# A mixture-of-experts stage: 256-token blocks with the first weight held in the array, against 128-token blocks with the tokens held

## The diff under test

A block has 256 slots, so 70 blocks replace 132. The first product holds a 128 by 128 piece of W1 in the array and streams 256 tokens, so that `mid` comes out with the hidden units on the partitions, as the second product needs it; the transposes of `mid` go. W1 is split in the first turns of the first half, two experts at a time, by ScalarE and GpSimd, written to `w1s` in DRAM, and read back for every block into one of four buffers (`stage`). W2 stays on chip, and is loaded and split behind the first half as before. The blocks are no longer interleaved two and two: TensorE does the first product of a block, the rows of the next, then the second product. Each block has two indirect adds of 128 rows.

```diff
+BLOCK = 256
+HALVES = BLOCK // 128
+SLOTS = TOKENS + BLOCK
+BLOCKS = (2 * TOKENS + E * (BLOCK - 1)) // BLOCK
...
+    w1s = nc.dram_tensor("w1s", (E, 128, 4 * F), F32, kind="Internal").ap()
...
+            w2_s = sb(ctx, "w2_s", [128, E, FC * 2 * C], R32)
+            w2_v = w2_s[:, :, :].rearrange("p e (c k d) -> p (e c) k d", k=2, d=C)
+            stage = [sb(ctx, f"stage{n}", [128, 4, F], R32) for n in range(4)]
+            xb = [sb(ctx, f"xb{n}", [128, HALVES, ROWLEN + CB]) for n in range(4)]
+            midt_hi, midt_lo = (sb(ctx, n, [128, FC, BLOCK], R32) for n in ("midt_hi", "midt_lo"))
+            yb = [sb(ctx, f"yb{n}", [128, HALVES, C]) for n in range(2)]
+            y_lo = sb(ctx, "y_lo", [128, HALVES, C])
+            b2_rows = sb(ctx, "b2_rows", [2, E, C], R32)
...
-            XT, MID, MT, Y = 0, (1, 2), (3, 4), 5
+            XT, MID, Y = 0, (1, 2, 3), (4, 5)
+            PAIR = FC // len(MID)
...
+                    def fetch_w1(e):
+                        n = e % 2
+                        wait(sp, w1_lo, 2 * (e - 1))
+                        sp.dma_start(w1_raws[n][:, 0, :], w1a[:, e, :]).then_inc(w1_raw[n], 16)
+                        sp.dma_start(w1_raws[n][:, 1, :], w1b[:, e, :]).then_inc(w1_raw[n], 16)
+                    def keep_w1(e):
+                        n = e % 2
+                        sp.wait_ge(w1_hi, e + 1)
+                        sp.wait_ge(w1_lo, 2 * (e + 1))
+                        sp.dma_start(w1s[e, :, 0:3 * F], w1_rows[n][:, 0:3, :]).then_inc(w1_out[n], 16)
+                        sp.dma_start(w1s[e, 0:CB, 3 * F:4 * F], w1_rows[n][0:CB, 3, :]).then_inc(w1_out[n], 16)
...
+                    def fetch_stage(j, n):
+                        i = n * UN + j
+                        e = sp.value_load(expert_of[0:1, bass.ds(i, 1)], min_val=0, max_val=E - 1)
+                        wait(sp, b_mid, len(MID) * (i - 3))
+                        sp.sem_inc(passed, 1)
+                        rows = w1s[bass.ds(e, 1), :, :].rearrange("o p (k f) -> p (o k) f", k=4)
+                        sp.dma_start(stage[j][:, 0:3, :].bitcast(F32), rows[:, 0:3, :]).then_inc(stage_in[j], 16)
+                        sp.dma_start(stage[j][0:CB + 2, 3, :].bitcast(F32), rows[0:CB + 2, 3, :]).then_inc(stage_in[j], 16)
+                    def fetch_rows(j, n):
+                        i = n * UN + j
+                        wait(sp, e_y, HALVES * (i - 3))
+                        wait(sp, id_set, i - 3)
+                        first = sp.value_load(slot_of[0:1, bass.ds(i, 1)], min_val=0, max_val=SPARE)
+                        rows = slots[bass.ds(first, BLOCK), :].rearrange("(q p) c -> p q c", p=128)
+                        sp.dma_start(xb[j][:, :, 0:ROWLEN], rows).then_inc(block_in[j], 16)
+                        sp.dma_start(xb[j][:, :, ROWLEN:ROWLEN + CB], rows[:, :, HEAD + CA:ROWLEN]).then_inc(block_in[j], 16)
...
                     def turn_in(j, n):
                         i = n * UN + j
-                        pe.wait_ge(e_dup, i + 1)
+                        pe.wait_ge(block_in[j], 32 * (n + 1))
                         wait(pe, e_hi, i)
                         wait(pe, e_lo, i)
...
+                        for q in range(HALVES):
+                            pe.transpose(ps[:, XT, q * 128:(q + 1) * 128], xb[j][:, q, HEAD:HEAD + CA], ident[:, :])
+                            mm = pe.transpose(ps[:, XT, BLOCK + q * 128:BLOCK + (q + 1) * 128],
+                                              xb[j][:, q, HEAD + CA:ROWLEN + CB], ident[:, :])
+                        mm.then_inc(b_xt, 1)
+                    def up(j, n):
                         i = n * UN + j
-                        xh, xl = x_hi[j % 2], x_lo[j % 2]
                         pe.wait_ge(e_hi, i + 1)
                         pe.wait_ge(e_lo, i + 1)
-                        for half in range(2):
-                            wait(pe, (e_mid0, e_mid1)[half], i)
-                            dst, cols = ps[:, MID[half], 0:F // 2], slice(half * F // 2, (half + 1) * F // 2)
-                            for k, (x_part, w_part) in enumerate((
-                                    (xh[:, 0:128], w1a_hi), (xh[:, 0:128], w1a_lo), (xh[:, 128:256], w1b_hl),
-                                    (xl[:, 0:128], w1a_hi), (xl[0:CB + 2, 128:256], w1b_hb[0:CB + 2, :, :]))):
-                                mm = pe.matmul(dst, x_part, w_part[:, bass.ds(e, 1), cols], start=(k == 0), stop=(k == 4))
+                        pe.wait_ge(stage_in[j], 32 * (n + 1))
+                        wait(pe, e_tlo, len(MID) * i)
+                        own, rest = slice(0, BLOCK), slice(BLOCK, 2 * BLOCK)
+                        for p, b in enumerate(MID):
+                            for m in range(PAIR):
+                                c = p * PAIR + m
+                                cols = slice(c * 128, (c + 1) * 128)
+                                dst = ps[:, b, m * BLOCK:(m + 1) * BLOCK]
+                                for k, (w_part, x_part) in enumerate((
+                                        (stage[j][:, 0, cols], x_hi[:, own]), (stage[j][:, 1, cols], x_hi[:, own]),
+                                        (stage[j][:, 2, cols], x_hi[:, rest]), (stage[j][:, 0, cols], x_lo[:, own]),
+                                        (stage[j][0:CB + 2, 3, cols], x_lo[0:CB + 2, rest]))):
+                                    mm = pe.matmul(dst, w_part, x_part, start=(k == 0), stop=(k == 4))
                             mm.then_inc(b_mid, 1)
-                    def turn_mid(j, n):
+                    def down(j, n, e):
                         i = n * UN + j
...
+                        wait(pe, e_y, HALVES * i)
+                        for p in range(len(MID)):
+                            pe.wait_ge(e_thi, len(MID) * i + p + 1)
+                            for c in range(p * PAIR, (p + 1) * PAIR):
+                                for q in range(HALVES):
+                                    pe.matmul(ps[:, Y[q], 0:2 * C], midt_hi[:, c, q * 128:(q + 1) * 128],
+                                              w2_s[:, bass.ds(e, 1), c * 2 * C:(c + 1) * 2 * C], start=(c == 0), stop=False)
+                        for q in range(HALVES):
+                            main = ps[:, Y[q], C:2 * C]
+                            for c in range(FC):
+                                if q == 0 and c % PAIR == 0:
+                                    pe.wait_ge(e_tlo, len(MID) * i + c // PAIR + 1)
+                                pe.matmul(main, midt_lo[:, c, q * 128:(q + 1) * 128],
+                                          w2_s[:, bass.ds(e, 1), c * 2 * C + C:(c + 1) * 2 * C], start=False, stop=False)
+                            pe.matmul(main, ones_b2[:, :], b2_rows[:, bass.ds(e, 1), :], start=False, stop=True).then_inc(b_y, 1)
+                    def turn(j, n):
                         i = n * UN + j
...
+                        e = pe.value_load(expert_of[0:1, bass.ds(i, 1)], min_val=0, max_val=E - 1)
+                        up(j, n)
+                        if there(i + 1):
+                            turn_in((j + 1) % UN, n + (j + 1) // UN)
+                        down(j, n, e)
                     pe.wait_ge(tables, TABLE_STEPS)
-                    pe.wait_ge(consts_set, CONSTS + 4)
-                    pe.wait_ge(w1b_set, 2)
                     turn_in(0, 0)
                     pe.wait_ge(bias_in, 16 * 4)
...
+                    pe.wait_ge(hi_set, 2)
+                    pe.wait_ge(lo_set, 2)
+                    each_block(pe, turn)
...
+                        if early(i, -2):
+                            split_w1(0)
+                            split_w1(1)
+                        if early(i, -1):
+                            split_w1(4)
+                        if early(i, 0):
+                            split_w1(7)
...
+                    def split_w1(e):
+                        n = e % 2
+                        act.wait_ge(w1_raw[n], 32 * (e // 2 + 1))
+                        wait(act, w1_out[n], 32 * (e // 2))
+                        packed = w1_rows[n].bitcast(R32)
+                        act.activation(packed[:, 0, :], w1_raws[n][:, 0, :], ACT.Copy)
+                        act.activation(packed[:, 3, :], w1_raws[n][:, 1, :], ACT.Copy)
+                        act.activation(packed[0:CB, 2, :], w1_raws[n][0:CB, 1, :], ACT.Copy).then_inc(w1_hi, 1)
...
+                        act.wait_ge(b_y, HALVES * i + q + 1)
+                        wait(act, e_y, HALVES * (i - 1) + q + 1)
+                        act.activation(y_lo[:, q, :], ps[:, Y[q], 0:C], ACT.Copy, scale=xb[j][:, q, WEIGHT:WEIGHT + 1]).then_inc(e_cross, 1)
                     def turn(j, n):
                         i = n * UN + j
...
+                        wait(act, b_y, HALVES * i)
+                        for p, b in enumerate(MID):
+                            act.wait_ge(b_mid, len(MID) * i + p + 1)
```

(125 more changed lines are left out.)

224 lines of the change are left out of this document (66 added, 158 removed).

## The program it belongs to

```python
h = relu(x @ Wr1.T + br1); score = h @ Wr2.T + br2
_, idx = top_k(score, 2)
w = softmax(where(mask, score, -inf))        # mask: the two chosen
for e in range(8):                           # D = 192, F = 768
    mid = relu(x @ W1[e].T + b1[e])
    ye = mid @ W2[e].T + b2[e]
    out = out + w[..., e:e + 1] * ye
```

## The kernel as it stood

| what | us |
|---|---|
| three runs | 1290.15, 1293.01, 1298.79 |
| median | 1293.01 |
| span of the profiled execution | 1291.1 |
| PE busy | 1036.6 (80%) |
| VectorE (DVE) busy | 770.6 (60%) |
| ScalarE (ACT) busy | 574.6 (45%) |
| GpSimd (POOL) busy | 534.8 (41%) |
| L878, the indirect add, one | 1.561 for the instruction, 3.5 from issue to landing |
| L812, ACT, 384 columns, one | 0.489 |
| L1236, DVE, 384 columns, one | 0.548 |
| L858, POOL, 1500 columns, one | 3.177 |
| first product of the first block starts (chain of waits) | 669.93 |

### One profiled run, no edit

How to read it: one execution, slowest core, us unless ns; L and a number is a source line. 1 busy time by engine, 2 the same in 40 slices (tenths; PEclk the granted TensorE clock), 3 DMA queues, 4 the chain that set the end, 5 groups by cost and what they waited for, 6 DMA issues and landing times.

```text
span 1291.1 us, 23702 instructions
## 1 busy us (share of the span) xinstructions
PE 1036.6 (80%) x5564; PEld 859.6 (67%) x5565; DVE 770.6 (60%) x1861; ACT 574.6 (45%) x1157; POOL 534.8 (41%) x428
## 2 busy tenths in 40 slices
PE   3886977877778776343229999999999999999996
PEld 2444454535454535141229999999999999999996
DVE  2379997978797976564734544445444454444443
ACT  2365745554454535331414444444444444444442
POOL 0013246372727373847443333333333333433333
PEclk8986978786878777566559999999999999999999
DMA  3000102020303023432112332222222222322232
GB/s 96 13 13 2 35 27 60 21 66 1 86 0 86 0 73 141 129 152 71 52 37 39 45 44 43 43 43 43 43 43 43 43 43 43 45 41 43 44 46 29
DMA packets 73122, 63.45 MB, mean 49 GB/s; under 512 B 24747, under 2 KB 68727, under 8 KB 72439
## 3 DMA queue, kind: packets, MB, share of 16 engines
q0 software_dynamic: 31296, 25.68, 13.5%
q1 hardware_dynamic: 41783, 37.27, 9.8%
HBM read 30.15 MB, written 32.57 MB: 49 GB/s over the span
## 4 chain that ended last, share of the span: by engine, by line
PE 52%; DVE 20%; issue 12%; POOL 7%; DMA 4%; ACT 3%; SPq 1%; DVEq 0%; POOLq 0%; ACTq 0%
PE ps L590 18%; PE ps L614 11%; POOL slots L835 7%; PE ps L600 7%; PE ps L617 6%; DMA slots<-rows_s,posu 3%; DVE mixed_cols L918 3%; PE ps L438 2%; DVE wkv_cols L938 2%; DVE late_cols L975 2%; DVE late_cols L979 2%; DVE st L898 1%; PE ps L574 1%; DVE wkv_cols L945 1%; PE ps L618 1%
## 5 line engine op out<-in xcount | busy, mean ns | idle before, releaser
L878 POOL DMA_INDIRECT out_rows<-yb,ids x132 | 206.1, 1561 | 386.2 <-DMA out_rows<-yb,ids 251.8
L835 POOL DMA_INDIRECT slots<-rows_s,posu x128 | 194.9, 1522 | 168.7 <-issue 168.7
L1221 DVE SCALAR_TENSOR_TENSOR yb<-ps,xb,y_lo 128x192 f32<-128x192 f32 x132 | 55.2, 418 | 307.2 <-ACT y_lo L800 274.4
L812 ACT ACTIVATE midt_hi<-ps 128x384 fp32r<-128x384 f32 x264 | 115.4, 489 | 231.2 <-PE ps L600 231.2
L614 PE MATMUL ps<-w_s,midt_hi 128*128 x792 | 195.5, 355 | 1.5 <-DVE yb L1221 1.5
L438 PE MATMUL ps<-mixed_cols,late_cols 128*128 128x500 f32 x336 | 162.5, 639 | 26.4 <-DVE mixed_cols L930 25.1
L438 PEld LDWEIGHTS ps<-mixed_cols,late_cols 128*128 128x128 f32 x336 | 68.7, 211 | 111.5 <-issue 90.3
L1236 DVE TENSOR_TENSOR midt_lo<-ps,midt_hi 128x384 fp32r<-128x384 f32 x264 | 133.6, 548 | 0.0
L614 PEld LDWEIGHTS ps<-w_s,midt_hi 128*128 128x128 f32 x792 | 125.5, 189 | 3.9 <-issue 2.3
L617 PE MATMUL ps<-w_s,midt_lo 128*128 x792 | 125.5, 267 | 0.0
L617 PEld LDWEIGHTS ps<-w_s,midt_lo 128*128 128x128 f32 x792 | 125.3, 189 | 0.0
(11 more groups left out here) (178 smaller groups left out, 2136.9 us busy)
## 6 DMA issues: line engine op xcount, KB each, us to landing
xb<-slots SPq DMA_DIRECT2D x132, 98.0 KB, 1.9
out_rows<-late_cols SPq DMA_DIRECT2D x8, 750.0 KB
w_s<-in_w SPq DMA_DIRECT2D x4, 1152.0 KB, 8.7
late_cols<-in_x SPq DMA_DIRECT2D x9, 390.6 KB
w1b_hl<-in_w1b SPq DMA_DIRECT2D x4, 768.0 KB, 6.7
w1a_lo<-in_w1a SPq DMA_DIRECT2D x4, 768.0 KB, 11.7
out_rows<-yb,ids POOLq DMA_INDIRECT x132, 3.5
slots<-rows_s,posu POOLq DMA_INDIRECT x128, 4.4
```

The source lines that it names most:

```text
L812: act.activation(midt_hi[:, half * FC // 2:(half + 1) * FC // 2, :], ps[:, MT[half], 0:F // 2].rearrange("p (c m) -> p c m", m=128), ACT.C ...
L835: pool.indirect_dma_start(out=slots, out_offset=bass.IndirectOffsetOnAxis(posu[:, k, g:g + 1], 0), in_=xrow[:, k, g, :], in_offset=None, b ...
L878: pool.indirect_dma_start(out=out, out_offset=bass.IndirectOffsetOnAxis(ids[j % 2][:, 0:1], 0), in_=yb[j % 2][:, :], in_offset=None, bound ...
L1221: dve.scalar_tensor_tensor(yb[j % 2][:, :], ps[:, Y, C:2 * C], xb[j][:, WEIGHT:WEIGHT + 1], y_lo[:, :], ALU.mult, ALU.add).then_inc(e_y, 1)
```

## A guess before measuring

TensorE was taken to set the expert stage's pace: 1293 - 57 (stage) - 10 (earlier start) + 15 (early turns' W1 work) = 1241 us. Predicted 1240 us, range 1213 to 1275.

## On the chip

The kernel now needs 1.0% more time.

The changed kernel took 1307.49 us (median of four, 1302.77 to 1312.51) beside 1294.67 us of the kernel before on the same chip: ratio 1.0102, interval 1.0065 to 1.0138. It is slower by 1%; 1240 us were forecast, 53 less than the 1293 us that the prediction started from. The profiled executions have spans of 1300.9 and 1291.1 us.

The account below looks back on a forecast made before the run.

Parts of the forecast that it names:

- the early turns: First half: loading, splitting and storing W1 adds 22 us of ScalarE copies and 26 of GpSimd subtractions, partly idle time; 15 us lost.
- 30 matmuls of 256 columns: First product of a 256-token block in the expert stage: about 0.13 us each (estimate), 3.9 us per block.
- the twelve of 384 columns: Matmuls of 384 columns in each 256-token expert-stage block: 0.18 us each, 2.2 us per block.
- The traffic of 1.38 MB per block: Expert stage: W1 loads at 172 GB/s, three blocks ahead, hide behind 8 us.
- the twelve matmuls of 192 columns and the two bias matmuls: Expert-stage block: 1.4 us together, with 192-column matmuls priced at 0.103 us each.
- The last turns: Before the expert stage: W1 splits leave VectorE, GpSimd's scatters are no longer slowed, and the stage starts about 10 us earlier.
- Gaps, start and end: Expert stage: 0.15 us of gaps on 7.9 us makes 8.05 us per block, 563 us for 70 blocks.
- The strongest way to slower: Expert stage: weight traffic delays scatter-adds, GpSimd's chain takes 9.2 us per block, 644 us, ending about 1320; slower by over 1%: 0.08.

## Afterwards

### Why the prediction was wrong

The change was forecast to take 53 us off and added about 13. Two steps of the sum failed. Inside a block, the bias matmul was priced like its neighbours, though the change cut it from 68 rows of the array to two: with zero rows put back to 68 and nothing else changed the kernel took 1266.9 us instead of 1307.5. In the early turns, the split of W1 was priced at 15 us by busy time, and it delayed the third turn by 29.1: without it, and with raw weights copied later, the kernel took 1287.0 us.

**What was right.** TensorE does set the pace of the expert stage, and with the first weight held in the array, 30 matmuls of 256 columns take 3.6 us of a block (forecast 3.9), and the twelve of 384 columns 2.2 (as forecast). The traffic of 1.38 MB per block does hide behind TensorE: without it after four blocks the block stayed at 8.34 us, and the kernel took 1300.7 us, so near that the intervals overlap.

**The main cause in the stage: the two bias matmuls were mis-sized.** The prediction gave the twelve matmuls of 192 columns and the two bias matmuls of a block 1.4 us together, by the 0.103 us from start to start seen in the kernel before. They took 2.14. The 192-column price was right (0.107 us where no two-row matmul is near), but the bias matmul had changed its shape unnoticed: 68 rows of the array before, two rows after. With zero rows filled up to 68 and nothing else changed, the block fell from 8.34 to 7.64 us and the kernel from 1307.5 to 1266.9 us, which is faster than the kernel before by 2.2%. In two other pairs of kernels that differ only in this the gain was 49.5 us, the full 70 times 0.70, and 54.5 us, with stops between blocks that were 9.4 us shorter. With the two-row matmuls put side by side, so that the array goes to two rows once per block, half of it came back: 8.00 us per block and 1281.7 us. Seen in the trace, the start after a two-row matmul is 0.28 us away where it is 0.11 after one of 68 rows, and the neighbours lose as much again.
The Trainium skill, in TensorEngine Tiling (Array Packing), section Key Properties, says: "Changing tiling mode (not just tile) drains the TensorE"; its section Tiling Modes has modes for 32 rows. The extra 0.35 us for each two-row matmul among full ones would fit that; that the two rows ran in such a mode is not shown by the records. In the expert stage only 2, 66, 68 and 128 rows were run, and the 66-row matmuls of the first product cost what their 128-row neighbours did (one of each together 0.23 us).

What was left of the stage's gain without the repair is small: a block of before took 4.47 us in full stream (684.64 to 689.11), two of them 8.9. So the change saved 0.6 us per 256 slots, 40 us for the 66 double blocks of before, and paid 33 us for four blocks more; about 5 us came from less time outside the stream of blocks (26 us against 31). That makes the 11.7 us measured. With the repair a block saves 1.3.

**The second cause: the early turns.** The forecast lost 15 us there, with 22 us of copies on ScalarE and 26 of subtractions on GpSimd partly in idle time. It was 29.1 us at the third turn. The busy time itself was not far off (a copy took 0.84 us, a subtraction 1.82 where 1.6 were forecast); what failed is the count of only 15 us lost, with the rest hidden in idle time. Load, copy, subtraction and store of W1 stand on the chain of waits, between attention's own operations on the same engines, with DMA waits of 6.87 and 4.95 us among them. Without this work and with raw copies where nothing waited for them, the expert stage began at 666.2 instead of 691.4 us and the kernel took 1287.0 us, 20.5 less. Its third turn was still 3.6 us later than in the kernel before (92.48 against 88.92); two further kernels with the same early turns had 92.72 and 88.86, so that much varies between executions. How the rest splits between engine time and waiting wasn't tried.

**The last turns.** About 10 us were to come back as VectorE's splits of W1 left them. The delay shrank from 29.1 to 21.5 us, 7.6 back, and without any split the stage began 3.7 us before that of the kernel before though its third turn was 3.6 us late, 7.3 back: both near the forecast.

**Gaps, start and end.** The prediction allowed 0.15 us per block, 10.5 us in all, and took no slow start and no end into the new stage, though the 620 us that it compared with hold both. They came to 26: the four stops at the turns of TensorE's loop took 9.4 us, and behind each the stream began at the 1.2 GHz level (a granted clock of 0.50 in the 3 us behind the first), 7.6 us more; the slow start took 1.7 and the adds behind the last matmul 7.7. The kernel before stopped for 0.73 to 0.96 us at the turns of its loop, and its granted clock was 1.00 in the 3 us behind each of the nine. The stops were 2.1 to 5.8 us long in the different kernels, with nearly the same TensorE loop; they are not made by the weight traffic (8.6 us in all without it). What sets their length stays open.

**The sum.** The stage was forecast at 563 us and took 609.5; 49 us are the bias matmuls; the rest is near nothing because two errors cancelled, which is luck: the other matmuls were priced 0.26 us per block too high (7.64 against 7.9 us), 18 us in all, and gaps, start and end some 16 us too low. The start was forecast 5 us later and came 21.5 us later. These are 46 and 17 us, 63 of the 66 between the sum of the prediction, 1241, and 1307.5. With both causes taken out the kernel took 1232.5 us, though W1 was then not split at all, so this is a bound and not a better version.

**The strongest way to slower** that the prediction named, adds held back by traffic at 9.2 us per block, did not set the time, but part of its mechanism is there: the adds landed 5.7 us after issue in the median (up to 9.2) instead of 3.5, and 3.9 without the weight traffic. That stayed hidden behind blocks of 8.34 us. Where the block fell to 7.64 us, TensorE waited for adds only 2.7 us, but the chain that ended last, from 700 us on, ran for 35% through landings of adds, and for 58% with the early turns freed as well. So the adds are close to being the next limit.

### What to carry to other kernels

Read the price of a matmul from rows of the same array shape as well as the same columns: one small matmul among full ones, here a bias of two rows, cost as much as four of its ordinary neighbours (0.46 against 0.107 us), and filled up to 68 rows with zeros it cost no more than one of them (0.11). Preparation that is moved into a pipeline's first turns is priced by the chain of load, compute and store that it adds, not by the idle time of its engines, and here the steady turns gave none of the delay back. When a loop body grows, look at the stops at its turns and at the clock behind them. And when a stage is compared with its successor, give both a start and an end.

### What the hardware showed that was not expected

- A two-row matmul among 128-row ones took 0.35 us more than one of 68 rows: 8.34 against 7.64 us for a block with two of them.
- Four DRAM-to-DRAM copies in rows of 3 KB, issued one behind another, held the issuing queue for 3.7, 7.1, 14.9 and 14.9 us (three of 3 MB, the last of 1.5 MB), and copies of a quarter of these sizes for 5.1, 11.9, 16.4 and 14.8 us. The frames issued behind them landed 22.8 and 22.1 us after their issue.
- A stop of 2.4 us at a loop's turn, after 100 us of full stream, was followed by a granted clock of 0.50 in the next 3 us, where it had been 1.00. Stops of 0.73 to 0.96 us in the kernel before were followed by 1.00. In the kernel without the weight traffic, stops of 2.06 and 2.27 us were followed by 0.50 and stops of 2.12 and 2.16 us by 1.00, so near this length it went either way. The Trainium skill, in TensorE: Matmul & The Clock Gate, section What's actually happening, has activity release the throttle; the traces agree in that the clock goes back to 1.00 while TensorE is busy, and they show its two levels.
- Adds (indirect DMAs of 128 rows) landed 3.5 us after issue in the median with 43 GB/s on the queues, and 5.7 us with 222 GB/s.
